# Graph network layers: one tile in eighty of the gathered source rows is fetched row by row by SyncE instead of by GpSimd

## The diff under test

In 18 of the 202 groups (21, 31, ..., 191) GpSimd gathers seven tiles in place of eight. SyncE first loads the 128 source indices of the eighth tile into a small buffer, then reads them into registers eight at a time, and issues for each one a transfer of a single row of 512 bytes into one partition of a buffer of its own (`fetched`). It does so for 15 rows in each of nine steps, from 11 groups ahead of the group that uses them. VectorE's second add of such a group becomes two, one for three tiles and one for the fetched tile.

```diff
--- before.py
+++ after.py
@@ -26,6 +26,10 @@
 NX = 6
 WIN_AFTER = 3
 IDX = 8
+
+ROW_TURN = 10
+ROW_FIRST = 21
+ROW_BATCH = 8
 
 BD = 4
 BLK = 64
@@ -73,6 +77,7 @@
             self.chunks.append((t, n))
             t += n
         self.C = len(self.chunks)
+        self.row_groups = list(range(ROW_FIRST, self.G - 1, ROW_TURN))
         self.counts_at()
         self.nodes_at()
         self.dense_at()
@@ -93,6 +98,24 @@
             done = want
         assert done == self.CG
         self.cg_step = [g for g in range(self.G) for _ in self.cgs[g]]
+
+    def gathered(self, g):
+
+        return J - (g in self.row_groups)
+
+    def landed(self, g):
+        return 16 * sum(self.gathered(i) for i in range(g % XB, g + 1, XB))
+
+    def row_steps(self):
+
+        per = -(-P // (ROW_TURN - 1))
+        rows, loads = {}, {}
+        for k, g in enumerate(self.row_groups):
+            at = g - 1 - ROW_TURN
+            loads[at - 2] = k
+            for i, a in enumerate(range(0, P, per)):
+                rows[at + i] = (k, a, min(P, a + per))
+        return rows, loads
 
     def ticks(self, g):
         return 2 if g >= self.G - 16 else 1
@@ -298,6 +321,8 @@
         ranges = sb("ranges", [P, 2, -(-G // IDX)])
         half_sums = [sb(f"half_sums{b}", [P, D]) for b in range(2)]
         fold = sb("fold", [P, W])
+        fetched = [sb(f"fetched{b}", [P, D]) for b in range(2)]
+        row_ix = [sb(f"row_ix{b}", [P // ROW_BATCH, ROW_BATCH], I32) for b in range(2)]
         rel = dst_all[:, :, :].bitcast(F32)
         win = sb("win", [P, 2, NB, TW], F16)
         iota_b = win[:, 0, 0:NB // TW, :].rearrange("p b t -> p (b t)")
@@ -390,6 +415,8 @@
 
         s_ea = [sem(f"s_ea{b}") for b in range(2)]
         s_xg = [sem(f"s_xg{b}") for b in range(XB)]
+        s_ix = [sem(f"s_ix{b}") for b in range(2)]
+        s_row = [sem(f"s_row{b}") for b in range(2)]
         s_T = sem("s_T")
         s_eaT = sem("s_eaT")
         s_mm = sem("s_mm")
@@ -618,6 +645,30 @@
                 sp.dma_start(ys[s][0:slab_blocks(s)[1], 0:slab_blocks(s)[0], :],
                              slab_rows(y_dram, s)).then_inc(t_y[max(0, s - EARLY + 1)], 16)
 
+            def row_indices(k):
+                g = plan.row_groups[k]
+                if k >= 2:
+                    sp.wait_ge(s_row[k % 2], 16 * P * (k // 2))
+                sp.dma_start(row_ix[k % 2][:, :].unsqueeze(2),
+                             src[g * GE:(g + 1) * GE].rearrange("(i q j) -> i q j", q=ROW_BATCH, j=J)[:, :, J - 1:J],
+                             allow_slow_non_contiguous=True).then_inc(s_ix[k % 2], 16)
+
+            row_now = {}
+
+            def fetch_rows(k, a, b):
+                if a == 0:
+                    sp.wait_ge(s_ix[k % 2], ring(k, 2))
+                    if k >= 2:
+                        sp.wait_ge(s_pre, 2 * plan.row_groups[k - 2] + H)
+                for p in range(a, b):
+                    if p % ROW_BATCH == 0:
+                        i = p // ROW_BATCH
+                        _, row_now["at"] = nc.values_load_multi_w_load_instructions(
+                            row_ix[k % 2][i:i + 1, :], engines=[mybir.EngineType.SP], min_val=0, max_val=N - 1)
+                    sp.dma_start(fetched[k % 2][p:p + 1, :],
+                                 xb_dram[bass.ds(row_now["at"][p % ROW_BATCH], 1), :]).then_inc(s_row[k % 2], 16)
+
+            rows_at, row_loads = plan.row_steps()
             x_at = {}
             for c in range(C):
                 x_at.setdefault(max(plan.at[c][0] - 2, plan.at[c - 1][9] if c else 6), []).append(c)
@@ -639,6 +690,10 @@
                     sp.wait_ge(b_out, 48)
                 for c in x_at.get(g, []):
                     load_x(c)
+                if g in row_loads:
+                    row_indices(row_loads[g])
+                if g in rows_at:
+                    fetch_rows(*rows_at[g])
                 for u in pieces_in.get(g, []):
                     load_piece(u)
                 for c in y_at.get(g, []):
@@ -714,8 +769,8 @@
             pool.iota(iota_b[:, :], [[1, NB]], base=0, channel_multiplier=0,
                       allow_small_or_imprecise_dtypes=True).then_inc(s_ioc, 1)
 
-            def gather(table, index, rows_, signal):
-                for j in range(J):
+            def gather(table, index, rows_, signal, tiles=J):
+                for j in range(tiles):
                     pool.indirect_dma_start(rows_[:, j, :], None, table,
                                             bass.IndirectOffsetOnAxis(ap=index[:, j:j + 1], axis=0)).then_inc(signal, 16)
 
@@ -726,7 +781,8 @@
                     pool.wait_ge(b_out, 48)
                 if g >= XB:
                     pool.wait_ge(s_seg, g - XB + 1)
-                gather(x if g < NX else xb_dram, src_all[:, place(g), :], xg[g % XB], s_xg[g % XB])
+                gather(x if g < NX else xb_dram, src_all[:, place(g), :], xg[g % XB], s_xg[g % XB],
+                       plan.gathered(g))
 
             def constants():
                 pool.iota(binid[:, :], [[P, BT]], base=0, channel_multiplier=1,
@@ -1171,15 +1227,23 @@
 
             def adds(g):
                 b = g % XB
-                dve.wait_ge(s_xg[b], 16 * J * (g // XB + 1))
+                dve.wait_ge(s_xg[b], plan.landed(g))
                 if g < NX:
                     nc.vector.tensor_add(xg[b][:, :, :], xg[b][:, :, :],
                                          tab_be.unsqueeze(1).broadcast_to([P, J, D])).then_inc(s_be, 1)
                     dve.wait_ge(s_be, g + 1)
                 for h in range(H):
                     dve.wait_ge(s_mm, 2 * g + h + 1)
-                    m = xg[b][:, h * JH:(h + 1) * JH, :]
-                    nc.vector.tensor_add(m, psM[h][:, :].rearrange("p (j d) -> p j d", j=JH), m).then_inc(s_pre, 1)
+                    part_M = psM[h][:, :].rearrange("p (j d) -> p j d", j=JH)
+                    if h and g in plan.row_groups:
+                        k = plan.row_groups.index(g)
+                        m = xg[b][:, JH:J - 1, :]
+                        nc.vector.tensor_add(m, part_M[:, 0:JH - 1, :], m)
+                        dve.wait_ge(s_row[k % 2], 16 * P * (k // 2 + 1))
+                        nc.vector.tensor_add(xg[b][:, J - 1, :], part_M[:, JH - 1, :], fetched[k % 2][:, :]).then_inc(s_pre, 1)
+                    else:
+                        m = xg[b][:, h * JH:(h + 1) * JH, :]
+                        nc.vector.tensor_add(m, part_M, m).then_inc(s_pre, 1)
 
             def one_hots(cg):
                 dve.wait_ge(c_dup, cg // 4 + 1)
```

## What the kernel has to compute

```python
src, dst = edge_index[0], edge_index[1]
msg = relu(x[src] + edge_attr @ We.T + be)
aggr = segment_sum(msg, dst, num_segments=N)
h = (1.0 + eps) * x + aggr
h = h @ W1.T + b1
h = (h - bn_rm) * rsqrt(bn_rv + 1e-5) * bn_g + bn_b
h = relu(h) @ W2.T + b2
h = relu(layernorm(h) * ln_g + ln_b + x)
x = layernorm(x + h)
# second layer
aggr = segment_sum(x[src] @ W, dst)
x = layernorm(x + aggr + x @ W_self)
```

## Baseline

| | |
|---|---|
| time, median of 3 | 2131.54 us (2131.4 to 2132.12) |
| the profiled execution | 2130.89 us |
| its span | 2129.2 us |
| TensorE, busy | 1716.4 us (81%) |
| TensorE weight loads, busy | 1341.9 us (63%) |
| VectorE, busy | 1261.2 us (59%) |
| ScalarE, busy | 958.7 us (45%) |
| GpSimd, busy | 1555.7 us (73%) |
| mean granted TensorE clock | 0.941 |
| share of the 16 DMA engines: SyncE's and ScalarE's queues, GpSimd's queue | 33.6% and 9.6%, 19.2% |

### One profiled run, no edit

The page is one execution under the profiler, slowest core; times in us unless marked ns, Lnnn a source line. Parts: engine busy times, 40 slices in busy tenths (PEclk is TensorE's granted clock), DMA queues, the critical chain, the costliest instruction groups (busy, mean ns, idle before and its releaser), DMA issues.

```text
span 2129.2 us, 39131 instructions
## 1 busy us (share of the span) xinstructions
PE 1716.4 (81%) x14357; PEld 1341.9 (63%) x14357; DVE 1261.2 (59%) x1969; ACT 958.7 (45%) x2107; POOL 1555.7 (73%) x1642
## 2 busy tenths in 40 slices
PE   5578677878877778878878888999878988878776
PEld 4466566667666666767767767666666665655554
DVE  6667776776776676777676777342242332433456
ACT  2256565556555555655555556332222322222323
POOL 6777777777777777777777777777777777777750
PEclk9789999899989999999999999999999999989988
DMA  7546565556655656667756756767656656756765
GB/s 226 176 144 198 182 185 184 164 188 203 195 169 184 185 190 210 191 182 224 219 183 208 233 183 208 212 217 202 178 172 190 197 175 178 177 150 174 187 139 131
DMA packets 382053, 398.81 MB, mean 187 GB/s; under 512 B 176831, under 2 KB 316091, under 8 KB 381219
## 3 DMA queue, kind: packets, MB, share of 16 engines
q1 hardware_dynamic: 313186, 208.47, 33.6%
q0 software_dynamic: 52544, 108.57, 19.2%
q10 hardware_dynamic: 16128, 79.21, 9.6%
HBM read 306.54 MB, written 89.55 MB: 186 GB/s over the span
## 4 chain that ended last, share of the span: by engine, by line
POOL 51%; issue 19%; PE 15%; DVE 12%; DMA 2%; ACT 0%; DVEq 0%; SPq 0%; ACTq 0%; POOLq 0%
POOL xg L719 50%; DVE lr L1202 4%; PE psD L1587 4%; PE psM L1465 3%; PE psC L1522 3%; DVE lr L1200 2%; PE psT L1455 2%; PE psC L1587 1%; DMA xg<-x_plus_be,src_all 1%; DVE hot L1027 1%; DVE parts_r L1061 1%; DMA ea<-in_edge_attr 1%; POOL lr L751 1%; DMA out_rows<-lr 1%; PE psT L1477 1%
## 5 line engine op out<-in xcount | busy, mean ns | idle before, releaser
L719 POOL DMA_INDIRECT xg<-x_plus_be,src_all x1568 | 1491.2, 951 | 477.9 <-issue 474.9
L1465 PE MATMUL psM<-WeT,eaT 128*128 128x128 f32 x3232 | 485.7, 298 | 154.3 <-DVE xg L1182 150.3
L1465 PEld LDWEIGHTS psM<-WeT,eaT 128*128 128x128 f32 x3232 | 437.2, 209 | 192.4 <-issue 162.1
L1182 DVE TENSOR_TENSOR xg<-psM,xg 128x512 f32<-128x512 f32 x404 | 259.3, 683 | 360.1 <-DMA xg<-x_plus_be,src_all 358.7
L833 ACT CAST cb_r<-psC 128x392 f16<-128x392 f32 x784 | 356.3, 494 | 251.9 <-PE psC L1522 244.3
L1522 PE MATMUL psC<-lr 128*128 128x196 f16 x3136 | 363.6, 254 | 125.4 <-DVE lr L1202 122.9
L803 ACT COPY eaT<-psT 128x512 f32<-128x512 f32 x404 | 237.0, 587 | 334.5 <-PE psT L1455 329.2
L1522 PEld LDWEIGHTS psC<-lr 128*128 128x128 f16 x3136 | 273.2, 102 | 172.6 <-DVE lr L1202 161.6
L1202 DVE TENSOR_TENSOR lr<-psI,keyd 128x3136 f16<-128x3136 f16 x196 | 348.6, 1778 | 0.0
L814 ACT ACTIVATE xg<-xg 128x512 f32<-128x512 f32 x404 | 253.3, 635 | 157.5 <-DVE xg L1182 131.6
L1169 DVE TENSOR_TENSOR acc<-acc,psT 128x64 f32 x202 | 44.8, 222 | 434.3 <-PE psT L1486 430.1
(11 more groups left out here) (166 smaller groups left out, 837.9 us busy)
## 6 DMA issues: line engine op xcount, KB each, us to landing
ea<-in_edge_attr SPq DMA_DIRECT2D x202, 512.0 KB
counts<-cb_r ACTq DMA_DIRECT2D x98, 784.0 KB
pn<-counts SPq DMA_DIRECT2D x108, 512.0 KB
xg<-x_plus_be,src_all POOLq DMA_INDIRECT x1568
pn<-counts SPq DMA_DIRECT2D x72, 256.0 KB
pn<-in_x SPq DMA_DIRECT2D x2, 1536.0 KB, 15.5
x_plus_be<-pn SPq DMA_DIRECT2D x2, 1536.0 KB
out_rows<-lr SPq DMA_DIRECT2D x12, 256.0 KB, 2.8
```

The lines of the kernel that those rows point to most:

```text
L719: pool.indirect_dma_start(rows_[:, j, :], None, table, bass.IndirectOffsetOnAxis(ap=index[:, j:j + 1], axis=0)).then_inc(signal, 16)
L1182: nc.vector.tensor_add(m, psM[h][:, :].rearrange("p (j d) -> p j d", j=JH), m).then_inc(s_pre, 1)
L1465: ins = nc.tensor.matmul(psM[h][:, j * D:(j + 1) * D], eaT[h][:, j, :], WeT[:, :], start=True, stop=True)
```

## Measured

The kernel now needs 20.1% more time.

The kernel with the change takes 2560.25 us (median of 4, 2555.47 to 2567.02) against 2131.47 us before: 1.201 times as long, 95% interval 1.1996 to 1.2029. That is 429 us more, far outside the range of the prediction. The profiled execution has a span of 2556.8 us.

A forecast was written before the change was run, and what follows sets the result against it. The prediction took GpSimd's gathers to set the pace: 22.6 us saved by 18 fewer gathers, less 2 us for the split add and consumers, 2131.5 - 20.6 = 2111 us, with SyncE's added work inside its idle time; range 2105 to 2190 us.

The forecast's parts named there:

- GpSimd's gathers set the pace: GpSimd's gather line: one gather costs 1.26 us, and 18 fewer, all on the path, save 22.6 us.
- The second add of VectorE and the consumers: VectorE's split add, under 4 us and mostly in slack, plus consumers that can't follow at once: 2 us taken off the gain.
- A one-row transfer takes 0.4 us of SyncE: SyncE's row fetches: small transfers take 0.26 to 0.44 us each to issue; at 0.4 us, 15 rows take 6 us.
- Address arithmetic and register loads: SyncE's step: 1 to 2 us on top of the transfers, 7 to 8 us in all, just inside 8.5 idle.
- The strongest way to slower: SyncE: register-addressed row 0.65 us, 15 take 9.75 us, attributes late, about 2330 us; chance 0.32 for any slowdown over 0.2%.

## Looking back

### Why the prediction was wrong

The main cause is an overload of SyncE, which issues transfers in program order. In the stretch in which rows are fetched it needs 2304 transfers x 0.41 us = 945 us and 288 batches of register reads (eight row indices each, with their range checks) x 2.9 us = 835 us, 1780 us in all. Before the change SyncE was idle for 1567 us of that stretch. It became the engine that sets the pace, the edge attributes came late (TensorE's transposes waited 290.5 us for them, 10.8 us before), and everything else waited. The account of the stretch, between the same groups: with the change (146 to 2370 us) SyncE waited 19 us and worked 2205 us; before (146 to 1930 us) it waited 1567 us and worked 217 us. The work grew by 1988 us, of which 1548 us fitted into what had been idle, and 440 us made the stretch longer. What follows the stretch was 12 us shorter, and the whole kernel became 429 us longer. With the range checks alone taken out, 590 us of that work, the kernel took 2110.7 us; with fixed addresses and so no register reads, 2109.4 us; with half as many fetched tiles, 2120.7 us; before, 2131.5 us.

Point by point:

- **GpSimd's gathers set the pace, 1.26 us each, and 18 fewer are worth 22.6 us.** Right for the kernel before. With seven gathers in the 18 groups and the split add, but with SyncE's fetches left out and zeros in place of those rows, the kernel took 2108.3 us, 23.8 us less than before. The same seven-tile groups are in the change, but the gain of an engine that no longer sets the pace can't be seen.
- **The second add of VectorE and the consumers cost about 2 us.** Not seen in that same run. The two adds of such a group took 0.55 and 0.28 us where one add of four tiles takes 0.68 us, so VectorE did 18 x 0.14 = 2.6 us more, and no more than noise of it is in the time.
- **A one-row transfer takes 0.4 us of SyncE, 15 take 6 us.** Right: 0.41 us apart, 6.2 us. With a fixed address they were 0.30 us apart, so the address in a register costs 0.1 us a row.
- **Address arithmetic and register loads add 1 to 2 us to SyncE's step (its work for one group), 7 to 8 us in all.** This is the step that failed; no row stood behind its figure. Reading eight indices into registers costs 2.9 us, and a step of 15 rows has 1.9 such batches: 5.4 us. With them the step needs 11.6 us, not 7 to 8, against 8.5 us of idle time (1727 us over 202 steps). What was left out are the range checks of the eight values, 2.05 us of the 2.9. Without them a batch adds 0.8 us, 1.5 us a step, which is within the 1 to 2 us; 15 rows then took 7.7 us, and the kernel 2110.7 us, the time that had been forecast.
- **The strongest way to slower: a row costs 0.65 us, SyncE sets the pace, 2330 us.** The right mechanism, underpriced and with its price in the wrong place: the transfer costs 0.41 us, and with its share of the batch (2.9 / 8 = 0.36 us) a row costs 0.77 us. It deserved to be the forecast, not the rival.

The price of a batch did not have to be guessed. VectorE reads group bases into registers in the same way in the kernel before, and its queue shows what that costs (instruction, count, ns min/median/max):

```profile
L1301 DVEq FUSED_REGOPS  x202: 183/183/206, 49.3 to 2062.8; - x101
L1301 DVEq SEQ_ASSERT  x202: 23/23/36, 49.5 to 2063.0; - x101
L1301 DVEq TENSOR_LOAD <-bases x26: 582/598/1430, 48.4 to 2061.9; - x26
```

FUSED_REGOPS and SEQ_ASSERT are the range check, TENSOR_LOAD the load. One load and eight pairs are 0.60 + 8 x (0.183 + 0.023) = 2.2 us even without the gaps. With 1.9 of these a step and 6 us of transfers the sum is 10.2 us against 8.5 us of idle time: an overload, from numbers that stood in the trace of the kernel before. The Trainium skill ("DMA: Bandwidth & Descriptors", section "Latency and other measured facts") gives about 600 ns as the floor of such a load. The trace is close to it on VectorE (582 ns the shortest, 598 ns the median), and on SyncE every load of eight values took longer (689 ns the shortest, 792 ns the median).

A second, smaller thing was not counted at all. Of the 1988 us of added work, 1988 - 1780 = 208 us is neither transfers at their usual rate nor batches. Summed over the stretch, 75 us of it are row transfers that took longer to issue than the usual 0.228 us (the longest 3.3 us), 43 us are the attribute loads (125.2 us for 178 of them, 82.5 us before), and 15 us the loads of the row indices. The rest, 75 us, is not told apart. That the queue at times did not accept a transfer at once fits the long ones, but no run isolated it. Where SyncE had idle time left, such delays cost nothing that shows: with fixed addresses the row transfers took 689 us to issue in all, more than the 600 us in the change, and the kernel took 2109.4 us.

### What to carry to other kernels

- Moving work to an engine that looks idle is a sum to be made per step: its idle time there against every instruction that the move brings, register reads and range checks included. Here the work cost nothing under the limit; over it, nearly each further microsecond came out as time for the whole kernel.
- An address from data costs more than its transfer. Look in the trace for the same idiom on another engine and take its price from there; where the values are known to be in range, the checks are the first thing to leave out.
- An engine that issues loads for everybody in program order has no unimportant work: here what it did for one tile in eighty held back the attributes of every group.

### What the runs showed of the hardware

- On SyncE, reading eight values from SBUF into registers took 0.79 us (median), and the range check of each value 0.26 us more, 2.9 us in all.
- A transfer of one 512-byte row was issued every 0.30 us with a fixed address and every 0.41 us with one from a register. Its issue alone took 0.25 us with the fixed address and 0.23 us with the other (medians), now and then up to 3.6 and 3.3 us.
- The mean granted TensorE clock was 0.941 before and 0.866 with the change, when TensorE waited 290.5 us for attributes (10.8 us before); it is a mean of stretches at full and at half clock. With the register reads taken out it was 0.937. The attribute transposes took 332 ns each in place of 285, but the products with We 294 ns in place of 298, so the mean times of instructions don't simply follow the mean clock. What the lower clock cost was not separated. It did not set the pace of the stretch, as SyncE waited only 19 us there.
